# A fourth block product as seven products of 256 columns in the gate and up stage, with a new order in a pair and a 2 KB dynamic DMA scratch

## The diff under test

P4 of the two units of a pair becomes a third such product, "D1" to "D7": F4 is split into halves, its operands lie in a new 12 KB area, and the gate and up quarters themselves are turned into the four sums in place. In each pair 2 x 16 matmuls of 128x512 go and 7 x 8 of 128x256 come. VectorE forms four more sums of 128x1024 and adds seven more PSUM results of 128x256 in each pair; ScalarE copies P7's result of both units to memory, so that block 21 is summed there. The order of the products in a pair, of VectorE's work and of the loads is new: the quarter (t=1, h=1) of the next gate unit is loaded after D3, that of the up unit after D4. The dynamic DMA scratch is set to 2,048 bytes, and the program's own area grows from 207 to 221 KB for each partition. The loads of x at the start wait for the third one before them.

```diff
 def mm_pair(g):
-    return [(g, "P1"), (g - 2, "B7"), (g, "P5"), (g - 2, "B4"), (g, "P6"), (g + 1, "P5"), (g, "P7"),
-            (g + 1, "P1"), (g, "P4"), (g, "A1"), (g, "A5"), (g, "A2"), (g + 1, "P6"),
-            (g, "A6"), (g, "A3"), (g + 1, "P7"), (g, "A7"), (g, "B1"), (g, "B5"), (g, "B2"),
-            (g + 1, "P4"), (g, "A4"), (g, "B6"), (g, "B3")]
+    return [(g, "P1"), (g - 2, "B5"), (g - 2, "B6"), (g + 1, "P1"), (g - 2, "B3"), (g - 2, "B7"),
+            (g, "P5"), (g - 2, "B4"), (g, "P6"), (g, "A1"), (g, "A5"), (g, "A2"), (g + 1, "P5"),
+            (g, "A6"), (g, "A3"), (g, "P7"), (g, "A7"), (g + 1, "P6"), (g, "A4"), (g, "D1"), (g, "D2"),
+            (g + 1, "P7"), (g, "D5"), (g, "D6"), (g, "B1"), (g, "D3"), (g, "D7"), (g, "B2"), (g, "D4")]
...
-MM_TURN = [(NGU, "P1"), (GL, "B7"), (NGU, "P5"), (GL, "B4")] + [(NGU, p) for p in ORDER[2:]]
+MM_TURN = [(NGU, "P1"), (GL, "B5"), (GL, "B6"), (NGU, "P5"), (GL, "B3"), (GL, "B7"), (NGU, "P6"), (GL, "B4")]
+MM_TURN += [(NGU, p) for p in ORDER[3:]]
...
-    nc = bass.Bass("TRN2", target_bir_lowering=False)
+    nc = bass.Bass("TRN2", target_bir_lowering=False, dynamic_dma_scratch_size=2048)
...
-            for gq in range(4):
-                x_load(0, gq)
-                x_load(1, gq)
-            for gq in range(4):
-                x_load(2, gq)
-                x_load(3, gq)
+            for n in range(16):
+                th, gq, kh = n // 8, n % 8 // 2, n % 2
+                if n >= 3:
+                    m = n - 3
+                    g.wait_ge(s_x[(2 * (m // 8) + m % 2) * 4 + m % 8 // 2], 16)
+                x_load(2 * th + kh, gq)
+            g.wait_ge(s_x[15], 16)
...
+                g.wait_ge(s_mm, MM[u - 2, "A3"])
+                g.wait_ge(s_sum, SM[u - 2, "As3"])
+                q_load(u, 0, 1)
                 g.wait_ge(s_mm, MM[u - 2, "P7"])
                 q_load(u, 1, 0)
-                g.wait_ge(s_mm, MM[u - 2, "P4"])
-                q_load(u, 1, 1)
                 g.wait_ge(s_mm, MM[u - 1, "P1"])
+                g.wait_ge(s_sum, SM[u - 1, "S2"])
                 g.wait_ge(s_sum, SM[u - 1, "S3"])
                 q_load(u + 1, 0, 0)
-                g.wait_ge(s_mm, MM[u - 2, "A3"])
-                q_load(u, 0, 1)
+                g.wait_ge(s_mm, MM[u - 2, "A4"])
+                q_load(u + 1, 0, 1)
                 g.wait_ge(s_mm, MM[u - 1, "P7"])
                 q_load(u + 1, 1, 0)
-                g.wait_ge(s_mm, MM[u - 1, "P4"])
+                g.wait_ge(s_mm, MM[u - 2, "D3"])
+                q_load(u, 1, 1)
+                g.wait_ge(s_mm, MM[u - 2, "D4"])
                 q_load(u + 1, 1, 1)
-                g.wait_ge(s_mm, MM[u - 2, "A4"])
-                q_load(u + 1, 0, 1)
-
-            g.wait_ge(s_mm, MM[GL, "P4"])
-            w_load(NGU, 1)
             g.wait_ge(s_mm, MM[GL, "A3"])
             w_load(NGU, 0)
...
+            g.wait_ge(s_mm, MM[GL, "D3"])
+            w_load(NGU, 1)
+            g.wait_ge(s_mm, MM[GL, "D4"])
             w_load(NGU + 1, 1)
...
     # VectorE, a pair
             for g in range(2, NGU, 2):
                 j = g // 2
+                addq(g - 2, "D4")
+                h22(j - 1)
+                h21(j - 1)
+                sum1(g)
+                addq(g - 2, "B5")
+                addq(g - 2, "B6")
+                sum2(g)
+                addq(g - 2, "B3")
                 addq(g - 2, "B7")
                 sum3(g)
-                sum1(g + 1)
                 addq(g - 2, "B4")
                 h12(j - 1)
+                small1(g, "A")
+                sum4(g)
+                sum1(g + 1)
+                sum2(g + 1)
+                addq(g, "A1")
+                sum4(g + 1)
+                small3(g, "A")
+                small2(g, "A")
+                addq(g, "A5")
+                small4(g, "A")
...
     # VectorE, before the first pair's D products
             sub_forms(F3)
+            sub_forms(F4)
+            small1(0, "D")
+            small3(0, "D")
```

More of the change, by code:

```diff
@@ L88, in ad_pair @@
 def ad_pair(g):
[L89 to L94, removed]
+    return [(g - 2, "D4"), (g - 2, "B5"), (g - 2, "B6"), (g - 2, "B3"), (g - 2, "B7"), (g - 2, "B4"),
+            (g, "A1"), (g, "A5"), (g, "A2"), (g, "12"), (g, "A6"), (g, "A3"), (g, "22"), (g, "A7"),
+            (g, "A4"), (g, "D1"), (g, "D2"), (g + 1, "12"), (g + 1, "22"), (g, "D5"), (g, "D6"),
+            (g, "B1"), (g, "D3"), (g, "D7"), (g, "B2")]
@@ L95 @@
+AD_ORDER = (AD_FIRST + [x for g in range(2, NGU, 2) for x in ad_pair(g)]
+            + [(GL, p) for p in ("D4", "B5", "B6", "B3", "B7", "B4")])
 AD = {x: n + 1 for n, x in enumerate(AD_ORDER)}
-BLOCKS = ("22", "21", "11", "12")
+BLOCKS = ("11", "22", "21", "12")
 SI = {(j, p): 4 * j + n + 1 for j in range(JH) for n, p in enumerate(BLOCKS)}
@@ L181, in build_program @@
     KB = 512
-    mem = sb("mem", [128, 207 * KB], F16)
+    mem = sb("mem", [128, 221 * KB], F16)
     scl_sb = sb("scl_sb", [128, 16], F32)
@@ L197, in build_program @@
     x3e = area(18, 12)
+    x4e = area(207, 12)
     s4u = area(31, 4)
@@ L216, in build_program @@
     s_hst = sem("s_hst")
-    s_spill = [sem("s_spill0"), sem("s_spill1")]
-    s_back = [sem("s_back0"), sem("s_back1")]
+    s_spill = [sem("s_spill%d" % i) for i in range(3)]
+    s_back = [sem("s_back%d" % i) for i in range(3)]
     s_h11, s_h12, s_h22, s_h21 = sem("s_h11"), sem("s_h12"), sem("s_h22"), sem("s_h21")
@@ L302, in xe, with pairw @@
     def xe(f, i):
-        return (x2e if f == "F2" else x3e)[:, i * 2048:(i + 1) * 2048]
+        return {"F2": x2e, "F3": x3e, "F4": x4e}[f][:, i * 2048:(i + 1) * 2048]
     def s4_of(u):
         return wsum[:, 2 * KH * 128:3 * KH * 128] if u % 2 == 0 else s4u
-    C_OF = {"A": bank[6], "B": bank[7]}
+    def pairw(g, x):
+        if x == "A":
+            return quad(g, 0, 1, KH), quad(g + 1, 0, 1, KH), ta
+        if x == "D":
+            return quad(g, 1, 1, KH), quad(g + 1, 1, 1, KH), ta
+        return s4_of(g), s4_of(g + 1), tb
+    C_OF = {"A": bank[6], "D": bank[7], "B": bank[6]}
     DB, EB = bank[2], bank[5]
@@ L320, in _ @@
             sy.dma_start(scl_sb[:, 0:3], scl).then_inc(s_cst, 16)
-            for i, f in enumerate((F2, F3)):
-                sy.wait_ge(s_xf, (4, 10)[i])
+            for i, f in enumerate((F2, F3, F4)):
+                sy.wait_ge(s_xf, (4, 10, 16)[i])
                 sy.dma_start(xsc[i], qhalf(f, 0, 1)).then_inc(s_spill[i], 16)
@@ L351, in _ @@
             a_load(0, 1)
-            sy.wait_ge(s_mm, MM[GL, "A7"])
+            sy.wait_ge(s_mm, MM[GL, "A4"])
             a_load(0, 3)
             a_load(0, 2)
+            a_load(1, 0)
+            a_load(1, 1)
+            sy.wait_ge(s_mm, MM[GL, "D5"])
+            sy.wait_ge(s_spill[2], 16)
+            sy.dma_start(qhalf(F4, 0, 1), xsc[2]).then_inc(s_back[2], 16)
+            sy.wait_ge(s_h, HB[JH - 1, "22"])
+            a_load(1, 3)
+            a_load(1, 2)
             sy.wait_ge(s_mm, MM[GL, "B5"])
@@ L503, in small @@
                     i.then_inc(s_mm, 1)
[L505 to L511, removed]
+                if p[0] in "ABD":
+                    x = p[0]
+                    f = {"A": F2, "B": F3, "D": F4}[x]
+                    cb = C_OF[x]
+                    wg, wu, w1 = pairw(u, x)
                     raw = lambda kh, ch: (lambda k: qhalf_k(f, kh, ch, k))
@@ L514, in _ @@
                     first = u == 0
+                    xf0 = {"A": 3, "B": 9, "D": 15}[x]
+                    xs0 = {"A": 0, "B": 5, "D": 9}[x]
                     if p[1] == "1":
-                        if a:
+                        if x == "A":
                             t.wait_ge(s_w[0][1], 16 * (u // 2 + 1))
-                        else:
+                            if not first:
+                                t.wait_ge(s_add, AD[u - 2, "B4"])
+                        if x == "D":
+                            t.wait_ge(s_w[0][3], 16 * (u // 2 + 1))
+                            if not first:
+                                t.wait_ge(s_add, AD[u - 2, "D4"])
+                        if x == "B":
                             t.wait_ge(s_sum, SM[u, "S4"])
[L520 to L523, removed]
+                            t.wait_ge(s_add, AD[u, "A4"])
+                        if first:
+                            t.wait_ge(s_xf, xf0)
                         small(cb, wg, 0, raw(0, 0), True)
                     if p[1] == "5":
-                        t.wait_ge(s_sum, SM[u, p[0] + "s1"])
-                        if a and not first:
+                        t.wait_ge(s_sum, SM[u, x + "s1"])
+                        if x == "A" and not first:
                             t.wait_ge(s_add, AD[u - 2, "B3"])
-                        if not a:
+                        if x == "D":
                             t.wait_ge(s_add, AD[u, "A3"])
-                        if a and first:
+                        if x == "B":
+                            t.wait_ge(s_add, AD[u, "D3"])
+                        if x == "A" and first:
```

(130 more changed lines are left out.)

118 lines of the change are left out of this document (48 added, 70 removed).

## The program it belongs to

```python
x  = ...                      # (4, 2048, 4096) fp32
xn = layernorm(x)             # no scale, no shift
attn = einsum("bsi,oi->bso", xn, weight) + bias               # 4096 x 4096
gate = silu(einsum("bsd,od->bso", xn, gate_w) * gate_s)       # 11008 x 4096, int32 values
up   = einsum("bsd,od->bso", xn, up_w) * up_s
out  = einsum("bsd,od->bso", gate * up, down_w) * down_s      # 4096 x 11008
return x + attn + out
```

## Baseline

| what (slowest core of the profiled execution) | value |
|---|---|
| its own time | 3577.99 us |
| its span | 3576.4 us (cores 3539.4 to 3576.4) |
| mean granted TensorE clock of that core | 0.987 |
| TensorE matmuls busy | 3509.2 us (98%), 18432 matmuls |
| of these 128x512 at L495 / 128x256 at L501 | 13488 / 4816 |
| VectorE busy | 1811.9 us (51%) |
| in the stretch 1000 to 2000 us: TensorE, VectorE, ScalarE busy | 1000.00, 541.97, 135.79 us |
| in that stretch: granted clock, DMA share | 1.00, 0.67 |
| waits of TensorE in the first 300 us, all | 56.7 us |
| waits of TensorE from 300 to 2000 us | none listed |
| TensorE busy from 2100 to 2200 us, the turn to the linear layer | 98.48 of 100 us |
| TensorE busy from 2200 to 3577 us | 1367.57 of 1377 us |

### One profiled run, no edit

The page is one execution under the profiler, slowest core; times in us unless marked ns, Lnnn a source line. Parts: engine busy times, 40 slices in busy tenths (PEclk is TensorE's granted clock), DMA queues, the critical chain, the costliest instruction groups (busy, mean ns, idle before and its releaser), DMA issues.

```text
span 3576.4 us, 50992 instructions; the slowest of 8 cores (3539.4 to 3576.4 us)
## 1 busy us (share of the span) xinstructions
PE 3509.2 (98%) x18432; PEld 1811.1 (51%) x18432; DVE 1811.9 (51%) x2413; ACT 309.3 (9%) x452; POOL 278.4 (8%) x492
## 2 busy tenths in 40 slices
PE   5899999999999999999999999999999999999999
PEld 1455555555555555555555554444444444444444
DVE  4745555555555555555555554344544454446443
ACT  3111111111111111111111110000000000000000
POOL 1000000000000000000000000000000000000000
PEclk9789999999999999999999999999999999999999
DMA  9456766666676666666666668987899889987886
GB/s 147 71 89 95 104 101 101 100 105 101 106 105 98 102 100 105 100 101 100 101 103 104 107 110 192 198 183 167 198 200 205 177 173 200 210 175 172 182 189 144
DMA packets 184644, 484.64 MB, mean 136 GB/s; under 512 B 16464, under 2 KB 50768, under 8 KB 178768
## 3 DMA queue, kind: packets, MB, share of 16 engines
q0 software_dynamic: 88704, 312.51, 59.1%
q1 hardware_dynamic: 62288, 108.04, 9.8%
q10 hardware_dynamic: 33408, 60.83, 5.1%
HBM read 709.38 MB, written 84.41 MB: 222 GB/s over the span
## 4 chain that ended last, share of the span: by engine, by line
PE 94%; DMA 2%; DVE 2%; issue 1%; another core or an unknown queue 0%; ACT 0%; POOL 0%; DVEq 0%; POOLq 0%; ACTq 0%
PE ps L495 79%; PE ps L501 15%; DMA mem<-dw 1%; DMA mem<-xf 1%; DMA mem<-wt 0%; DVE mem L777 0%; DVE mem L784 0%; ACT mem L1100 0%; DVE mem L667 0%; DVE mem L914 0%; DVE mem L1001 0%; POOL mem L399 0%; DVE mem L904 0%; PE ps L481 0%
## 5 line engine op out<-in xcount | busy, mean ns | idle before, releaser
L495 PE MATMUL ps<-mem 128*128 128x512 f16 x13488 | 2981.6, 381 | 22.8 <-DVE mem L667 15.0
L495 PEld LDWEIGHTS ps<-mem 128*128 128x128 f16 x13488 | 1325.0, 98 | 1581.3 <-issue 100.3
L501 PE MATMUL ps<-mem 128*128 128x256 f16 x4816 | 576.6, 275 | 13.8 <-DVE mem L731 7.2
L501 PEld LDWEIGHTS ps<-mem 128*128 128x128 f16 x4816 | 474.8, 99 | 129.4 <-issue 20.3
L837 DVE TENSOR_TENSOR mem<-ps,mem 128x256 f32<-128x256 f32 x602 | 249.8, 421 | 367.9 <-PE ps L501 349.9
L667 DVE TENSOR_TENSOR mem<-mem 128x2048 f16<-128x2048 f16 (+2 forms) x150 | 177.6, 1184 | 96.2 <-PE ps L495 81.2
L406 POOL DMA_DIRECT2D mem<-gp x172 | 91.4, 533 | 1475.9 <-PE ps L495 785.8
L1030 DVE SCALAR_TENSOR_TENSOR mem<-ps,scl_sb,mem 128x512 f32<-128x512 f32 x144 | 108.0, 750 | 165.3 <-PE ps L495 163.5
L682 DVE TENSOR_TENSOR mem<-mem 128x2048 f16<-128x2048 f16 (+2 forms) x150 | 177.3, 1182 | 8.8 <-DVE mem L693 7.2
L673 DVE TENSOR_TENSOR mem<-mem 128x2048 f16<-128x2048 f16 (+2 forms) x150 | 177.7, 1185 | 7.0 <-DVE mem L667 0.5
L821 DVE TENSOR_TENSOR mem<-ps,mem 128x512 f32<-128x512 f32 x86 | 59.5, 691 | 210.0 <-PE ps L495 210.0
(11 more groups left out here) (60 smaller groups left out, 770.5 us busy)
## 6 DMA issues: line engine op xcount, KB each, us to landing
mem<-gp POOLq DMA_DIRECT2D x172, 512.0 KB, 6.9
mem<-up POOLq DMA_DIRECT2D x172, 512.0 KB, 9.0
mem<-dw POOLq DMA_DIRECT2D x64, 896.0 KB, 10.7
yac<-mem ACTq DMA_DIRECT2D x168, 256.0 KB, 8.5
mem<-yac SPq DMA_DIRECT2D x168, 256.0 KB, 8.1
mem<-wt POOLq DMA_DIRECT2D x32, 1024.0 KB, 11.9
mem<-dw POOLq DMA_DIRECT2D x32, 960.0 KB, 12.0
hfd<-mem SPq DMA_DIRECT2D x43, 512.0 KB, 4.5
```

Of the source, the lines that this page charges most:

```text
L495: i = t.matmul(out, lhs(k), form(k), start=(start and k == 0), stop=(k == n - 1), skip_group_check=True)
L501: i = t.matmul(out[:, 0:256], w[:, o + k * 128:o + (k + 1) * 128], x(k), start=(start and k == 0), stop=(k == 7), skip_group_check=True)
```

## Timing with the edit

The edit saved 0.65% of the run time.

Timed beside the kernel before in the first comparison, the change took 3556.13 us (median of 11 runs, 3552.37 to 4249.88), the kernel before 3660.52 us (median of 10). Both medians mix in executions in which a whole die ran at a lower clock; the ratio leaves them out: 0.9935, 95% interval 0.9923 to 0.9947, so 0.65% faster, some 23 us. On a later occasion the same two kernels gave 1.0014, interval 1.0003 to 1.0025: there the change was not faster. Most of this part is about that difference. The later runs are from two chips; which chip the first comparison ran on is not known.

A forecast was written before the change was run, and what follows sets the result against it. TensorE was taken to bound the kernel in gate and up, busy throughout. 3578 us - 34 (pairs) + 8 (VectorE's order) + 5 (turn) + 5 (start) = 3562 us, range 3538 to 3608 us.

The forecast's parts named there:

- The work taken from TensorE: Gate and up pairs: 6.90 us of matmuls go and 6.11 come, 0.79 us less a pair, 34 us over 43 pairs.
- VectorE's order gives some back: Gate and up pairs: VectorE's tighter order, with little slack before A3 and D4, costs 0.2 us a pair, 8 us in all.
- The turn, 5 us: Turn to the linear layer: bottom weights, asked for only after D3, land late; TensorE waits about 5 us at P5.
- The start, 5 us: Kernel start: four more forms of F4 on VectorE and the throttled loads of x cost 5 us more.
- The base, 3578 us: Whole kernel: the time of the kernel before, 3578 us, from which the forecast's savings and costs were counted.
- The strongest way to slower: Each pair: gate quarter lands after 12 us, TensorE waits some 2.4 us, about 3665 us; slower by over 2% given 0.08.

## Afterwards

### Why the prediction came near in its total and missed in its terms

The forecast was 3562 us from a base of 3578: 34 us less in the pairs, 8 back for VectorE's tighter order, 5 at the turn, 5 at the start. The measured 3556 lies in its range, but by luck: two of its steps failed, the cost of the start and the base that it set out from, and their errors went opposite ways. In what follows, the kernel is cut at two points, the first product P1 of unit 2 (the start of the second pair) and P1 of unit 86 (the start of the linear layer, 42 pairs later). In the change three small products more, 2.6 us, lie behind each of the two points.

- **The work taken from TensorE: right.** A pair was to lose 32 matmuls of 128x512 at 216 ns and gain 56 of 128x256 at 109 ns, 0.79 us less. The trace of the change has the same 216 and 109 ns. The Trainium skill, "TensorE: Matmul & The Clock Gate", Part 2, Back-to-back issue gap, gives for a matmul by itself a gap of 512/2.4 plus about 2.5 ns, some 216 ns; the traces agree with it at 512 columns (3.45 us for 16), and by the same form at 256 (3.49 us for 32). For a stream with a weight load before each matmul, as it is here, the same section has some 131 ns at 512 columns; here it took 216, and the measurement decides.
- **VectorE's order gives some back: right, in size too.** 0.2 us a pair was allowed. On an ordinary core the 42 pairs became 24.1 us shorter, where 42 x 0.79 is 33.2, so 0.22 us a pair was given back. One wait behind this was shown: with D4 put 4.3 us behind D7 instead of 0.87, the 42 pairs took 1932.9 to 1933.0 us on all eight cores instead of 1940.3 to 1940.7, which is 0.18 us a pair, and the first core to end did so about 7 us earlier. Another is left at A6: the 16 large matmuls ahead of it take 3.76 us in some pairs where 3.45 is usual.
- **The turn, 5 us: the wait right, its train missed.** P5 waited 5.0 to 5.5 us for the sum of the linear layer's bottom weights, which were asked for only after D3 (at 2102.84 us on the slowest core; the sum starts at 2114.35). What was left out is that TensorE's clock falls in that wait: the granted clock was 0.50 from 2116 to 2120 us, the 1.2 GHz level, and P5 took 2.3 to 2.7 us longer. The part from P1 of unit 86 to the end grew by 9.2 to 10.1 us; less the 2.6 us that were only moved there, the cost is 6.6 to 7.5 us. It is read from traces; no run took this wait away.
- **The start, 5 us: the term that failed.** It counted VectorE's four new forms and the spaced loads of x, and no more. In fact P1 of unit 2 came 9.2 us later on an ordinary core and 18.1 us later in the slowest, and with the 2.6 us that moved behind it and the 0.8 saved in the first pair that is a cost of about 12.6 us on the ordinary core and 21.5 us between the slowest ones (the kernel before had by then lost some 3 us to the low clock that is told of below). Three things were not in the sum. The second of F4's forms has to wait for the spill of half of F4 to DRAM: 8.0 us on the slowest core, where the spill landed after 15.5 us, and nothing on the four cores where it landed after some 7. Behind it D5, the first product that needs VectorE's list to be through with the forms, waits 13.8 us on the slowest core and 5.9 on the ordinary one, and D6 waits 2.2 us more. And the clock falls to the 1.2 GHz level (0.50 from 142 to 160 us on the slowest core), so that the 56 small matmuls from D5 on take 3.9 and 2.8 us longer. Together these are 19.9 and 10.9 us. With F4's forms and their wait left out of the first pair, on the same chip, the kernel took 3539.0 us instead of 3552.8; P1 of unit 2 then still came at 146.7 to 150.0 us, against 141.0 to 143.8 on the ordinary cores of the kernel before. The loads of x and the scratch, put alone into the kernel before, gave a ratio of 0.9993 (0.9975 to 1.0012).
- **The base, 3578 us: taken as the kernel's own, the other step that failed.** It was that of a core which had a granted clock of 0.81 for 159 us. Six of the eight cores ended at 3539 to 3545 us in the same profile, and the cores view said so before the forecast was made. For the 42 pairs the slowest core took 25.4 us more than an ordinary one, some 24 of them by this stretch. On a chip where no core of the kernel before ended beyond 3549 us, at mean clocks of 0.995 to 0.997, that kernel ended at 3547.6 us and the change at 3552.8: ratio 1.0014.

So the main cause of the measured 0.65% is the low clock of the slowest core of the kernel before, which the change's slowest core did not have: some 24 us in the 42 pairs and 3 before them. The kernel's own gain is near nothing: the pairs give every core 24 to 26 us at the same clock, and the start and the turn take most or all of it back (before P1 of unit 2 and behind P1 of unit 86 an ordinary core took 9.2 and 10.1 us more, and the slowest 18.1 and 9.2 us more than the slowest of before). Alone this left 5 us of gain on an ordinary core and, where the slowest core of before had no long stretch of low clock, a loss of 5 us on the slowest. The 22.4 us by which the slowest core's span shrank in the first comparison are 24.3 won in the pairs less 27.3 lost at both ends, plus the 25.4 us that the slowest core of the kernel before took longer for its pairs than an ordinary one. The strongest way to slower, the gate quarter landing after 12 us, did not come: with the change these loads took 5.3 us in the median, and the sum that waits for one (1.46 us) is not on TensorE's path.

Open: why the change did not have that stretch of clock in any profiled core. A pause of TensorE does not prevent it: with a pause of 6.7 us put into the first pair, the kernel before took 0.29% longer, and in six of eight executions core 6 or 7 still ended at 3570 to 3579 us at a lower mean clock. With the change's wait at D5 cut to 0.73 us no profiled core had the stretch either, but on those two chips the kernel before ended at 3551 to 3572 and at 3545 to 3551 us, so they tell little. Whether the order of the work or the chip decides was not settled. Open too: why the spill of F4 lands after some 7 us on four cores and after 15 us on four.

### What to carry to other kernels

Before a forecast, look at all cores: when the slowest is 30 us behind its neighbours at a lower clock, that is not the kernel's floor, and a gain measured against it may be that of the clock. Time both kernels on more than one occasion. When a change saves a little in each of many rounds, count what it costs once, at the first round and at the last: here 24 us won over 42 rounds were eaten by two places that happen once. For each new operand in the first round, follow the whole chain to it, the transfer that frees its buffer included, not only the engine time of forming it, and add what the clock loses when TensorE waits: 2 to 4 us after each long wait here.

### What the runs showed of the hardware

In the profile of the kernel before with a 6.7 us pause put in, all four cores of that die had 0.81 for some 15 us. The Trainium skill, "TensorE: Matmul & The Clock Gate", Part 1, tells of a peak-current limiter that takes a whole die to 13/16 of its clock and holds it while the load lasts. The level agrees (13/16 is 0.8125); in the first of these profiles it took half of a die and went away under load, and there the measurement decides.
- TensorE's clock fell to 0.50 in waits of 5 to 14 us. It was still at that level when the work began again: 16 matmuls of 128x512 behind the turn's wait took 5.8 to 6.1 us instead of 3.45.
- Spacing sixteen 512 KB loads so that three are under way, instead of asking for all sixteen within 12 us, left their end where it was: TensorE's products on the last of them began at 59.33 us before and at 59.48 us in the change (core 3 of both).
